# Splits of keys and values paired up and moved later, their loads with them, and a new order of one queue in the opening

**Trace summary.** The page is one execution under the profiler, slowest core; times in us unless marked ns, Lnnn a source line. Parts: engine busy times, 40 slices in busy tenths (PEclk is TensorE's granted clock), DMA queues, the critical chain, the costliest instruction groups (busy, mean ns, idle before and its releaser), DMA issues.

```text
span 711.5 us, 11765 instructions
## 1 busy us (share of the span) xinstructions
PE 703.1 (99%) x3097; PEld 580.0 (82%) x3097; DVE 526.8 (74%) x908; ACT 367.2 (52%) x770; POOL 334.8 (47%) x262
## 2 busy tenths in 40 slices
PE   9979999999999999999999999999999999999998
PEld 6768888888888888888888888888888888888887
DVE  7768777677767776777778777767777777787675
ACT  6646455445545554554455455545554554555441
POOL 3665544445454355444454543554436545445520
PEclk9999999999999999999999999999999999999999
DMA  8999999999999999999999999999999999999834
GB/s 277 320 328 341 347 280 302 305 290 311 306 309 301 282 297 318 292 311 300 298 302 298 309 292 300 310 289 311 279 308 330 291 297 277 313 323 300 265 97 180
DMA packets 116247, 209.64 MB, mean 295 GB/s; under 512 B 12924, under 2 KB 78844, under 8 KB 100232
## 3 DMA queue, kind: packets, MB, share of 16 engines
q1 hardware_dynamic: 116232, 209.47, 95.8%
HBM read 142.30 MB, written 33.55 MB: 247 GB/s over the span
## 4 chain that ended last, share of the span: by engine, by line
PE 93%; SPq 3%; DMA 3%; issue 0%; POOL 0%; DVE 0%; ACT 0%; POOLq 0%
PE ps_o L623 47%; PE ps_s L623 46%; DMA pb_sb<-p_sb 2%; SPq L192 2%; DMA q_sb<-in_x_first 1%; SPq L161 1%; POOL q_sb L335 0%; SPq L250 0%; SPq L253 0%; DVE ps_pT L523 0%; SPq L200 0%; ACT q_hi L376 0%; SPq L275 0%; DVE k_lo L482 0%; ACT k_hi L389 0%
## 5 line engine op out<-in xcount | busy, mean ns | idle before, releaser
L342 POOL TENSOR_TENSOR v_lo<-v_sb,v_hi 128x512 fp32r<-128x512 f32 x128 | 168.9, 1321 | 234.7 <-ACT v_hi L399 234.7
L414 ACT ACTIVATE p_sb<-ps_s,negmax 128x512 f32<-128x512 f32 x128 | 87.9, 687 | 311.1 <-DVE negmax L507 311.1
L335 POOL TENSOR_TENSOR q_sb<-q_sb,bias 128x512 f32<-128x512 f32 x126 | 169.4, 1346 | 119.0 <-DMA q_sb<-in_x_t 109.0
L507 DVE TENSOR_REDUCE negmax<-ps_s 128x1 f32<-128x512 f32 x128 | 88.3, 690 | 142.5 <-PE ps_s L623 142.5
L623 PE MATMUL ps_o<-v_hi,pT_hi 128*128 128x512 f32 x512 | 136.6, 389 | 2.6 <-issue 2.6
L623 PE MATMUL ps_s<-k_lo,q_hi 128*128 128x512 f32 x512 | 137.7, 390 | 1.1 <-DVE k_lo L482 1.1
L623 PE MATMUL ps_s<-k_hi,q_hi 128*128 128x512 f32 x512 | 137.7, 390 | 0.4 <-ACT q_hi L376 0.2
L623 PE MATMUL ps_s<-k_hi,q_lo 128*128 128x512 f32 x512 | 137.6, 390 | 0.2 <-DVE q_lo L482 0.2
L623 PE MATMUL ps_o<-v_hi,pT_lo 128*128 128x512 f32 x512 | 136.5, 388 | 0.0
L623 PE MATMUL ps_o<-v_lo,pT_hi 128*128 128x512 f32 x512 | 136.5, 389 | 0.0
L623 PEld LDWEIGHTS ps_o<-v_hi,pT_hi 128*128 128x128 f32 x512 | 95.8, 188 | 22.9 <-issue 3.0
(11 more groups left out here) (41 smaller groups left out, 297.5 us busy)
## 6 DMA issues: line engine op xcount, KB each, us to landing
v_sb<-in_fside SPq DMA_DIRECT2D x32, 1024.0 KB, 9.3
pb_sb<-p_sb SPq DMA_DIRECT2D x512, 64.0 KB, 5.2
x_sb<-in_x SPq DMA_DIRECT2D x32, 1024.0 KB, 8.5
out<-o_sb SPq DMA_DIRECT2D x127, 256.0 KB, 8.9
k_sb<-in_fside_t SPq DMA_DIRECT2D x31, 1024.0 KB, 9.2
q_sb<-in_x_t SPq DMA_DIRECT2D x30, 1024.0 KB, 9.2
bias<-in_embed_rows SPq DMA_DIRECT2D x30, 256.0 KB, 8.0
q_sb<-in_x_first SPq DMA_DIRECT2D x4, 256.0 KB, 4.7
```

What stands on the lines that cost most here:

```text
L335: pool.tensor_tensor(tile, tile, rows, ALU.add).then_inc(q_ready, 1)
L342: pool.tensor_tensor(v_lo[:, half, n, :], v_sb[:, half, n, :], v_hi[:, half, n, :].bitcast(F32), ALU.subtract).then_inc(vlo_done, 1)
L414: act.activation(p_sb[:, c % 4, :], ps_s[c % 4][:, :], ACT.Exp, bias=negmax[:, c % 4:c % 4 + 1], accum_out=rowsum[:, c % 4:c % 4 + 1]).the ...
L507: dve.reduce_max(negmax[:, c % 4:c % 4 + 1], ps_s[c % 4][:, :], axis=AX.X, negate=True).then_inc(max_done, 1)
```

**Old kernel.**

| what | value |
|---|---|
| time, median of 3 runs (lowest, highest) | 713.68 us (712.35, 714.35) |
| the profiled execution: its time, its span | 713.34 us, 711.5 us |
| TensorE (PE) busy | 703.1 us, 99% of the span, granted clock 1.00 |
| VectorE, ScalarE, GpSimd busy | 526.8 us (74%), 367.2 us (52%), 334.8 us (47%) |
| PE busy in 20.00 to 40.00, 40.00 to 60.00, 60.00 to 80.00 | 19.98, 16.25, 20.00 us |
| PE busy in 80.00 to 674.00 | all of it |
| one product (12 matmuls) in the chain that ended last | 2.72 us, two to a step of 5.44 us |
| DMA engines' busy share, bytes moved | 95.8% of 16 engines' span, 209.64 MB, mean 295 GB/s, up to 347 GB/s in one slice |
| VectorE's operations on one tile | 690 to 769 ns each |
| GpSimd's on one tile | 1,321 and 1,346 ns |

**Computes.**

```python
def _L0_cond_ref(query, key, value, braak_embed, braak_stages):
    bias = braak_embed[braak_stages][..., None]
    q = query + bias
    attn = jnp.einsum('bsd,btd->bst', q, key)
    attn = jax.nn.softmax(attn, axis=-1)
    return jnp.einsum('bst,btd->bsd', attn, value)
x = x + _L0_cond_ref(x, fside_BxSxS_0, fside_BxSxS_0, L0_cond_braak_embed, itok_B_0_5)
```

**Change tried.** In the steady steps, ScalarE makes the high parts of keys in pairs in phases 1 and 2 of a batch (phase is c % 4) for the next batch, and of values in pairs in phases 0 and 1 for the batch of the step itself; the low parts follow in the same phases (values, GpSimd) or one to three tiles behind (keys, VectorE: one each in phases 1 and 2, two in phase 3). Leads of the bias, the queries' high part and low part become 3, 2, 2 (were 4, 3, 2). The loads: queries of the next batch in phase 0 (were of the batch after next, in phase 2), values of the next batch in phase 2 (batch after next, phase 3), keys of the batch after next in phase 3 (phase 0), with the bias row. In the opening, the moves of tile 4 are issued before the keys and queries of batch 2, the queries of batch 2 are loaded in two pieces with the moves of tile 5 between them, and the hand-written orders run on for one or two more steps on each engine.

```diff
--- before.py
+++ after.py
@@ -14,9 +14,7 @@
 Q = 32
 QUADRANTS = (0, 2, 1, 3)
 
-LEAD_K_HI, LEAD_K_LO = 5, 4
-LEAD_BIAS, LEAD_Q_HI, LEAD_Q_LO = 4, 3, 2
-LEAD_V_HI, LEAD_V_LO = 2, 1
+LEAD_BIAS, LEAD_Q_HI, LEAD_Q_LO = 3, 2, 2
 LAG_SUM, LAG_PT, LAG_O, LAG_STORE = 1, 2, 3, 4
 UNROLL = 8
 FIRST = 11
@@ -27,8 +25,8 @@
 
 FIRST_K = 1
 
-OPENING = 6
-OPENING_SP = 5
+OPENING_ACT, OPENING_DVE, OPENING_POOL = 7, 8, 6
+OPENING_SP = 6
 OPENING_PE = 5
 
 
@@ -106,6 +104,7 @@
     bias_loaded = [sem(f"bias_loaded{n}") for n in range(2)]
     first_k_loaded = [sem(f"first_k_loaded{n}") for n in range(C)]
     second_q_loaded = sem("second_q_loaded")
+    third_q_loaded = sem("third_q_loaded")
     first_q_loaded = [sem(f"first_q_loaded{n}") for n in range(C)]
     k_loaded = [sem(f"k_loaded{n}") for n in range(2)]
     q_loaded = [sem(f"q_loaded{n}") for n in range(2)]
@@ -207,35 +206,34 @@
 
             def load_batch(m, c):
 
+
                 b, phase = c // C, c % C
-                if phase == 0 and exists(m, c + 2 * C):
-                    load(sp, k_sb[:, b % 2, :, :], f_t, b + 2, m, k_loaded[b % 2])
+                if phase == 0 and exists(m, c + C):
+                    load(sp, q_sb[:, (b + 1) % 2, :, :, :].rearrange("p j n s -> p j (n s)"), x_t_rows, b + 1, m,
+                         q_loaded[(b + 1) % 2])
                 if phase == 1 and exists(m, c):
                     load(sp, x_sb[:, b % 2, :, :], x_p, b, m, x_loaded[b % 2])
-                if phase == 1 and exists(m, c + 2 * C):
+                if phase == 2 and exists(m, c + C):
+                    load(sp, v_sb[:, (b + 1) % 2, :, :], f_p, b + 1, m, v_loaded[(b + 1) % 2])
+                if phase == 3 and exists(m, c + 2 * C):
+                    load(sp, k_sb[:, b % 2, :, :], f_t, b + 2, m, k_loaded[b % 2])
                     load_bias(m, b + 2)
-                if phase == 2 and exists(m, c + 2 * C):
-                    load(sp, q_sb[:, b % 2, :, :, :].rearrange("p j n s -> p j (n s)"), x_t_rows, b + 2, m,
-                         q_loaded[b % 2])
-                if phase == 3 and exists(m, c + 2 * C):
-                    load(sp, v_sb[:, b % 2, :, :], f_p, b + 2, m, v_loaded[b % 2])
 
             def step(m, c):
 
                 phase = c % C
                 pT_before, exp_now, out_now = count(m, c - 3), count(m, c + 1), count(m, c - LAG_STORE + 1)
-                k_lo_before, q_before = count(m, c + C), count(m, c - 1 + C - FIRST_Q)
-                q_lo_before, v_lo_before = count(m, c + 2), count(m, c + 1)
-
-
-                if phase == 0 and exists(m, c + 2 * C):
+                q_lo_before, v_lo_before = count(m, c), count(m, c - 2)
+                k_lo_before, q_before = count(m, c + 1), count(m, c + 1 - FIRST_Q)
+
+
+                if phase == 0 and exists(m, c + C):
+                    reach(qlo_done, q_lo_before)
+                if phase == 2 and exists(m, c + C):
+                    reach(vlo_done, v_lo_before)
+                if phase == 3 and exists(m, c + 2 * C):
                     reach(klo_done, k_lo_before)
-                if phase == 1 and exists(m, c + 2 * C):
                     reach(q_ready, q_before)
-                if phase == 2 and exists(m, c + 2 * C):
-                    reach(qlo_done, q_lo_before)
-                if phase == 3 and exists(m, c + 2 * C):
-                    reach(vlo_done, v_lo_before)
                 if exists(m, c - LAG_STORE):
                     reach(out_done, out_now)
 
@@ -281,22 +279,26 @@
             sp.wait_ge(exp_done, 4)
             move_probabilities(0, 3)
             load(sp, v_sb[:, 1, :, :], f_p, 1, 0, v_loaded[1])
-
-            sp.wait_ge(klo_done, C)
-            load(sp, k_sb[:, 0, :, :], f_t, 2, 0, k_loaded[0])
-            sp.wait_ge(qlo_done, C)
-            load(sp, q_sb[:, 0, :, :, :].rearrange("p j n s -> p j (n s)"), x_t_rows, 2, 0, q_loaded[0])
-            sp.wait_ge(q_ready, C - FIRST_Q)
-            load_bias(0, 2)
             sp.wait_ge(pT_done, 1)
             sp.wait_ge(exp_done, 5)
             move_probabilities(0, 4)
-            sp.wait_ge(vlo_done, C)
-            load(sp, v_sb[:, 0, :, :], f_p, 2, 0, v_loaded[0])
+
+            sp.wait_ge(klo_done, C)
+            load(sp, k_sb[:, 0, :, :], f_t, 2, 0, k_loaded[0])
+            sp.wait_ge(q_ready, C - FIRST_Q)
+            load_bias(0, 2)
+            sp.wait_ge(qlo_done, C)
+            sp.dma_start(q_sb[:, 0, 0, :, :], x_t[2, :, 0, :, :]).then_inc(third_q_loaded, 16)
             sp.wait_ge(out_done, 1)
+            sp.wait_ge(pT_done, 2)
+            sp.wait_ge(exp_done, 6)
+            move_probabilities(0, 5)
             store(0, 0)
-            sp.wait_ge(klo_done, 2 * C)
-            load_batch(0, 4)
+            sp.dma_start(q_sb[:, 0, 1:, :, :].rearrange("p j n s -> p j (n s)"), x_t_rows[2, :, 1:, :]
+                         ).then_inc(q_loaded[0], 16)
+            load_batch(0, 5)
+            sp.wait_ge(out_done, 2)
+            store(0, 1)
             run_steps(sp, step, first=OPENING_SP)
             for n in range(4):
                 sp.wait_ge(stored[n], 16 * N // 4 + (16 if n == (N - 1) % 4 else 0))
@@ -327,6 +329,11 @@
                 elif opening(m, c, FIRST_BIAS):
                     pool.wait_ge(bias_loaded[1], 16)
                     pool.wait_ge(q_loaded[1], 16)
+                elif opening(m, c, 2 * C) and j == 0:
+                    pool.wait_ge(bias_loaded[0], 32)
+                    pool.wait_ge(third_q_loaded, 16)
+                elif opening(m, c, 2 * C + 1) and j == 1:
+                    pool.wait_ge(q_loaded[0], 16)
                 elif j == 0:
                     wait(pool, bias_loaded[b % 2], m, 16, 16 * (b // 2 + 1))
                     wait(pool, q_loaded[b % 2], m, 16, 16 * ((b + 1) // 2))
@@ -343,7 +350,10 @@
                                    ALU.subtract).then_inc(vlo_done, 1)
 
             def step(m, c):
-                low_values(m, c + LEAD_V_LO)
+
+                if c % C < 2:
+                    low_values(m, c + c % C)
+                    low_values(m, c + c % C + 1)
                 add_bias(m, c + LEAD_BIAS)
 
 
@@ -355,12 +365,10 @@
                 low_values(0, n)
             for n in range(C + 1, 2 * C):
                 add_bias(0, n)
-            low_values(0, 4)
-            low_values(0, 5)
+            for n in range(C, 2 * C):
+                low_values(0, n)
             add_bias(0, 8)
-            low_values(0, 6)
-            add_bias(0, 9)
-            run_steps(pool, step, first=OPENING)
+            run_steps(pool, step, first=OPENING_POOL)
 
         @block.scalar
         def _(act):
@@ -417,9 +425,14 @@
             def step(m, c):
                 exponentials(m, c)
                 high_probabilities(m, c - LAG_PT)
-                high_keys(m, c + LEAD_K_HI)
+
+                if c % C in (1, 2):
+                    high_keys(m, c + 2 + c % C)
+                    high_keys(m, c + 3 + c % C)
                 high_queries(m, c + LEAD_Q_HI)
-                high_values(m, c + LEAD_V_HI)
+                if c % C < 2:
+                    high_values(m, c + c % C)
+                    high_values(m, c + c % C + 1)
 
 
             act.wait_ge(probe_ready, 1)
@@ -457,15 +470,14 @@
             high_queries(0, 7)
             exponentials(0, 5)
             high_probabilities(0, 3)
-            high_values(0, 4)
-            high_values(0, 5)
-            high_values(0, 6)
-            high_keys(0, 8)
-            high_keys(0, 9)
-            high_keys(0, 10)
+            for n in range(C, 2 * C):
+                high_values(0, n)
+            exponentials(0, 6)
+            high_probabilities(0, 4)
+            for n in range(2 * C, 3 * C):
+                high_keys(0, n)
             high_queries(0, 8)
-            high_values(0, 7)
-            run_steps(act, step, first=OPENING)
+            run_steps(act, step, first=OPENING_ACT)
 
         @block.vector
         def _(dve):
@@ -539,7 +551,11 @@
             def step(m, c):
                 maximum(m, c)
                 transpose_probabilities(m, c - LAG_PT)
-                low_keys(m, c + LEAD_K_LO)
+
+                if c % C > 0:
+                    low_keys(m, c + C - 1)
+                if c % C == C - 1:
+                    low_keys(m, c + C)
                 low_probabilities(m, c - LAG_PT)
                 low_queries(m, c + LEAD_Q_LO)
                 inverse(m, c - LAG_SUM)
@@ -606,9 +622,23 @@
             low_queries(0, 7)
             inverse(0, 4)
             result(0, 2)
+            maximum(0, 6)
+            transpose_probabilities(0, 4)
+            inverse(0, 5)
+            low_probabilities(0, 4)
+            result(0, 3)
             low_keys(0, 8)
             low_keys(0, 9)
-            run_steps(dve, step, first=OPENING)
+            maximum(0, 7)
+            low_keys(0, 10)
+            low_keys(0, 11)
+            low_queries(0, 8)
+            transpose_probabilities(0, 5)
+            inverse(0, 6)
```

(4 more changed lines are left out.)

**After the run.** Slower: a run takes 3.1% more time than it did.

| | before | after |
|---|---|---|
| time, median of 6 runs (lowest, highest) | 713.57 us (712.35, 714.35) | 738.96 us (730.37, 748.10) |
| profiled execution: time, span | 713.34, 711.5 us | 732.43, 730.6 us |
| PE busy to 60 us of 60 us | 54.47 us | 56.98 us |
| PE busy in 80 to 680 us of 600 us | 600.00 us | 590.43 us |

The change made the kernel slower: ratio 1.031, 95% interval 1.026 to 1.036. The ratio leaves out the two slowest runs of the changed kernel (748.10 and 741.62 us), which its median holds, so it is lower than the quotient of the medians.

A forecast was written before the change was run, and what follows sets the result against it. TensorE was taken to bound the kernel, never idle from 60 us on; removing opening stands of 2.65 + 1.10 = 3.75 us gave 713.7 - 3.75 = 709.9 us. Predicted: 710.0 us, range 708.8 to 714.5.

The forecast's parts named there:

- TensorE stands still twice in the opening, 3.75 us, and both stands go: Opening: TensorE's stands before tile 4's values and on tile 8's low keys should go, 2.65 + 1.10 = 3.75 us.
- The reason given: Opening: tile 4's probability moves, issued at 26.90, queued behind batch 1's values and batch 2's keys and queries; transposed at 40.20.
- The queries are ready 16.4 us after scores end and wanted at 19.0, which leaves 2.6 us: Steady steps: queries loaded one batch ahead are ready about 16.4 us after scores' end, wanted at 19.0; some 2.6 us left.
- The term for the issue: Steady steps, queries' load: issued 4.6 us after scores' end, from 66.61 to 71.16 in the profile before.
- VectorE's phase 3 fills 5.3 of 5.44 us: Steady steps: VectorE's work in phase 3, with two low keys, fills about 5.3 of 5.44 us.
- The two slacks: Steady steps: some 2.6 us left for the queries' load, and VectorE's phase 3 filling about 5.3 of 5.44 us.
- Half a microsecond in each of 30 batches would add 15 us: Steady steps: late load or VectorE behind each batch adds 15 us, ending at about 725 us; slower given 0.20.

**Why the prediction was wrong.**

It forecast 710.0 us (708.8 to 714.5) and "faster"; the changed kernel took 739.0 us, against 713.6 us before.

**"TensorE stands still twice in the opening, 3.75 us, and both stands go": mostly right.** One stand of 1.57 us stayed (the low part of the queries of tile 8, whose load is now split), and by the scores of tile 9 the change was 2.8 us ahead (50.02 against 52.84). The reason given, that the DMAs which move the probabilities of tile 4 stood behind three megabytes of loads, was incomplete. They did, but in the profile before ScalarE was a second limit (start, length, engine, instruction, idle before it):

```profile
40.55 0.63 ACT L376 ACTIVATE q_hi<-q_sb 128x512 fp32r<-128x512 f32 x1 [3.96 <-POOL q_sb L335]
...
42.27 0.58 ACT L407 ACTIVATE pT_hi<-ps_pT 128x512 fp32r<-128x512 f32 x1
```

It waited 3.96 us for the queries of tile 8, and the high probabilities of tile 4 came at 42.27 although their transpose had ended at 40.93. With the moves of tiles 4 and 5 alone put earlier, the kernel took 716.0 against 713.4 us. The change also rewrote ScalarE's order, putting tile 6's exponential and tile 4's high probabilities ahead of those queries, and that is the likely reason why it gains where the moves alone did not; it was read from the two traces and not run alone.

**"The queries are ready 16.4 us after scores end and wanted at 19.0, which leaves 2.6 us": the step that failed.** It judged the load of the queries by this margin. The sum asked for the wrong deadline: not when TensorE wants the queries, but when VectorE, which makes their low part in a fixed order, has to be at its next maximum. That maximum stands right behind the low part, a reciprocal and a result (0.15 and 0.73 us), and its scores end three steps, 16.3 us, after those that the sum starts from. With the prediction's own 16.4 us VectorE would come to it at 17.3, an estimate of 1.0 us too late instead of 2.6 us in hand. The term for the issue, 4.6 us after the scores' end, was short as well: it came from a step of the kernel before, in which VectorE was punctual. In a turn of the changed kernel the issue came at 234.89, 6.9 us after scores that ended at 228.02, because late moves of the batch before held the queue up. The 2.3 us more make the estimate 3.3 us late; in that turn the maximum began at 247.82, 3.5 us after its scores had ended (244.36). VectorE stood 2.86 us idle before that low part, which was made by 247.17 and wanted by TensorE at 247.82, so it was not what TensorE waited for. The maximum, the transpose and two low keys stood behind it, and TensorE waited for those keys: idle time before its weight loads on low keys grew from 22.2 to 43.4 us.

**"VectorE's phase 3 fills 5.3 of 5.44 us": right as a sum of work, wrong as a separate check.** There was little room there to catch up, so VectorE's waits for queries and keys (151 us in all) used up its slack, the time it waits for new scores, which fell from 142.5 to 16.0 us. The two slacks were judged side by side; they are in series.

**"Half a microsecond in each of 30 batches would add 15 us": the way thought unlikely is what happened, at 0.76 us a batch.** Its mechanism, a late load and VectorE behind at each batch's turn, was right. Slower was given a chance of 0.20.

The main cause of the measured outcome is the late load of the queries, one batch ahead and behind the moves of its step. With that one DMA issued ahead of the four moves and of the wait for their exponential, and everything else of the change kept, the kernel took 712.7 us, ratio 0.998 (0.996 to 1.000) where the change has 1.031. The strongest rivals fell: with the keys' load two steps earlier it took 734.8 us (ratio 1.027, with the change's 1.031 inside its interval), with the low keys spread one, two, one over the steps 734.0 us (1.031). Something was left once the queries came earlier in another way: with queries loaded two batches ahead, in the place of the values, it took 720.2 us (ratio 1.010), with keys two steps earlier as well 712.0 us (0.998). How much of that difference is the keys' load and how much the x load that changed places with it was not separated.

The Trainium skill, in Trainium Architecture — The Big Picture, section Inside one NeuronCore, says that each engine has an instruction stream of its own and that engines meet only through semaphores. The trace agrees, and shows the cost: VectorE, 72% busy, stood 2.86 us before one operand while other work was ready behind it.

**What to carry to other kernels.**

When a load moves later, take as its deadline the first point at which any in-order engine meets it in its stream, and follow what stands behind it there, up to the engine that bounds the kernel. The idle time of VectorE before new scores, its slack, went with the times here, though not in order within each group: 142.5 us in the kernel before (713.6 us), 68.0 with both pairs of loads swapped (712.0) and 52.3 with the queries first in the queue (712.7), against 16.0 in the change (739.0), 13.6 with the keys earlier (734.8) and 11.5 with the low keys spread out (734.0). In between was 26.1 with the queries two batches ahead: its profiled execution took 713.6 us and its median 720.2, so a slack that small was enough in one run and not in others. It says nothing of a loss in the opening: with the moves of tiles 4 and 5 alone put earlier it was 139.6 us at 716.0 us. And in a queue that serves both short urgent moves and long loads the order within one step matters: here it was worth 3% of the kernel.

**What the runs showed of the hardware.**

The granted clock of TensorE fell in the opening of two of the profiled executions, and not in step with the length of the pause. With the moves of tiles 4 and 5 alone put earlier, TensorE was busy without a break up to a pause of 3.35 us, and the two stretches after it had a granted clock of 0.50 (the lower level, 1.2 GHz) and 0.68 (that level for part of the stretch); four matmuls took 2.05 us instead of 1.07. The sets of four began 1.84 and 1.55 us apart instead of 0.91, so the clock cost about 1.6 us on top of the pause, an estimate. The stretches of that kernel (us, PE and PEld busy, DVE, ACT, POOL, granted clock, DMA share, GB/s):

```profile
42.00:44.00 2.00, 0.00 (x0) 0.00 (x0) 0.00 (x0) 2.00 (x6) 2.00 (x2) 0.97 1.01 406
44.00:46.00 2.00, 1.90 (x5) 1.56 (x6) 1.97 (x4) 1.55 (x3) 2.00 (x3) 0.50 1.04 434
46.00:48.00 2.00, 2.00 (x8) 1.58 (x7) 2.00 (x4) 0.74 (x3) 2.00 (x2) 0.68 0.97 404
```

With the queries first in the queue, a pause of only 1.99 us, again after busy stretches, was followed by the same fall:

```profile
46.00:48.00 2.00, 0.46 (x2) 0.42 (x3) 2.00 (x2) 0.00 (x0) 0.94 (x1) 1.00 0.92 369
48.00:50.00 2.00, 2.00 (x7) 1.57 (x6) 1.39 (x4) 1.12 (x2) 0.00 (x0) 0.52 1.18 366
```

In the profiled executions of the kernel before a pause of 2.65 us, of the changed one a pause of 1.57 us, and with the keys earlier a pause of 1.67 us left the clock at 1.00. Nor is one execution of a kernel like the next: the mean granted clock was below 1.00 (0.993 to 0.998) in 15 of the 28 executions of the kernel before that were timed beside the edits, in all four with the moves alone put earlier, and in none of the six of the change; where in those executions it fell was not recorded. So a short stand of TensorE could cost more than its length, and the length alone did not tell which. The Trainium skill, in TensorE: Matmul & The Clock Gate, section What's actually happening, says that the gate follows how busy the engine has been of late; the falls after pauses agree with that.

The run-to-run spread was a sign as well. From lowest to highest it was 2.0 us over 6 runs before the change and 17.7 us over 6 after it. Versions that kept some or all of the loss spread by 10.4 to 10.9 us over 4 or 6 runs. With the queries first it was 4.7 us over 10 runs, and the kernel before, timed beside it, spread by 6.6 us over 19, so 4.7 us is no more than its own. That a schedule whose slack is used up takes over the jitter of its loads fits this; it was not tested.
